# Feed-forward block of a Perceiver kernel: product order, per-tile waits and output scales applied to the weights

**Profiler page.** How to read it: one execution, slowest core, us unless ns; L and a number is a source line. 1 busy time by engine, 2 the same in 40 slices (tenths; PEclk the granted TensorE clock), 3 DMA queues, 4 the chain that set the end, 5 groups by cost and what they waited for, 6 DMA issues and landing times.

```text
span 979.1 us, 30797 instructions
## 1 busy us (share of the span) xinstructions
PE 950.7 (97%) x13287; PEld 702.6 (72%) x13287; DVE 690.5 (71%) x871; ACT 586.8 (60%) x1405; POOL 368.5 (38%) x406
## 2 busy tenths in 40 slices
PE   6999999999999999999999999988989999899998
PEld 6666666666666666666666666678977887789998
DVE  3788888888888888888888888763026564467886
ACT  5677766666666676666666666633236663336664
POOL 2354444444444444444444343330013333213332
PEclk9999999999999999999999999998989999999999
DMA  6110000010100000010001000049648998408992
GB/s 221 25 24 23 24 25 24 25 24 24 25 24 24 25 24 24 24 25 24 25 24 24 24 3 3 3 166 392 204 166 254 271 284 281 172 1 281 325 338 96
DMA packets 78297, 97.82 MB, mean 100 GB/s; under 512 B 21585, under 2 KB 56673, under 8 KB 78177
## 3 DMA queue, kind: packets, MB, share of 16 engines
q1 hardware_dynamic: 77088, 94.40, 30.0%
q10 hardware_dynamic: 1088, 1.57, 0.4%
HBM read 95.42 MB, written 0.13 MB: 98 GB/s over the span
## 4 chain that ended last, share of the span: by engine, by line
PE 89%; issue 3%; DVE 2%; POOL 2%; DMA 2%; ACT 1%; SPq 0%; ACTq 0%; DVEq 0%; POOLq 0%
PE ps L362 29%; PE ps L385 18%; PE ps L395 9%; PE ps L369 7%; PE ps L1511 6%; PE ps L1116 3%; PE ps L1015 3%; PE ps L1528 2%; PE ps L1532 2%; PE ps L1529 2%; PE ps L1105 1%; DMA m_shared_w<-in_m_sw 1%; PE ps L1107 1%; PE ps L1106 1%; POOL m_w_lo L1493 1%
## 5 line engine op out<-in xcount | busy, mean ns | idle before, releaser
L555 ACT ACTIVATE probs<-ps,x_peak 128x512 f32<-128x512 f32 (+1 forms) x400 | 269.1, 677 | 178.4 <-DVE x_peak L620 167.7
L620 DVE TENSOR_REDUCE x_peak<-ps 128x2 f32<-128x1024 f32 (+1 forms) x200 | 237.1, 1186 | 93.8 <-PE ps L385 93.8
L639 DVE STREAM_TRANSPOSE probsT<-probs 128x1024 f32<-128x1024 f32 (+1 forms) x200 | 242.9, 1215 | 13.0 <-ACT probs L555 12.2
L385 PE MATMUL ps<-keys,qT 64*32 64x512 f32 (+1 forms) x3200 | 195.5, 584 | 2.5 <-ACTq L561 1.6
L362 PE MATMUL ps<-ctxT_hi,wk_hi 128*128 128x512 f32 (+1 forms) x400 | 163.1, 408 | 0.8 <-ACT keys L545 0.8
L362 PE MATMUL ps<-ctxT_lo,wk_hi 128*128 128x512 f32 (+1 forms) x400 | 155.2, 388 | 0.0
L801 POOL TENSOR_SCALAR vals<-vals_t,x_side 128x512 f32<-128x512 f32 (+1 forms) x100 | 152.1, 1539 | 6.8 <-POOL x_totals L790 3.7
L362 PE MATMUL ps<-ctxT_hi,wk_lo 128*128 128x512 f32 (+1 forms) x400 | 154.2, 385 | 0.0
L362 PEld LDWEIGHTS ps<-ctxT_hi,wk_hi 128*128 128x128 f32 x400 | 75.4, 189 | 74.0 <-issue 39.8
L545 ACT COPY keys<-ps 128x512 f32<-128x512 f32 (+1 forms) x200 | 110.3, 577 | 28.9 <-PE ps L362 21.0
L767 POOL TENSOR_TENSOR ctxT_lo<-ctx_raw,ctxT_hi 128x512 fp32r<-128x512 f32 x48 | 61.6, 1285 | 133.5 <-ACT ctxT_hi L541 133.5
(11 more groups left out here) (258 smaller groups left out, 1308.1 us busy)
## 6 DMA issues: line engine op xcount, KB each, us to landing
m_w<-in_m_w SPq DMA_DIRECT2D x32, 1024.0 KB, 7.7
ctx_raw<-in_ctxT SPq DMA_DIRECT2D x24, 512.0 KB, 3.8
ctx_two<-in_ctxT SPq DMA_DIRECT2D x24, 512.0 KB, 4.0
ctx_one<-in_ctx SPq DMA_DIRECT2D x24, 512.0 KB, 5.0
x_shrinkT<-x_shrink SPq DMA_DIRECT2D x384, 1.0 KB, 1.7
f_h1T<-in_f_h1T SPq DMA_DIRECT2D x1, 4096.0 KB, 18.3
f_h2T<-in_f_h2T SPq DMA_DIRECT2D x1, 4096.0 KB, 27.9
m_shared_w<-in_m_sw SPq DMA_DIRECT2D x2, 1024.0 KB, 8.9
```

The costliest lines, as they stand in the source:

```text
L385: i = pe.matmul(m.ps[32 * j:32 * (j + 1), 2 * (t % 2) + odd, 0:nt * P], m.qT[rows, 4 * group + j, qs], m.keys[slot][rows, 4 * group + j, 0 ...
L555: i = act.activation(m.probs[t % 2][:, odd, 0:nt * P], m.ps[:, 2 * (t % 2) + odd, 0:nt * P], ACT.Exp, bias=m.peak[slot][:, 1, 2 * (t // 4) ...
L620: dv.tensor_reduce(m.peak[slot][:, 1, cs, t % 4], m.ps[:, 2 * (t % 2):2 * (t % 2) + 2, 0:nt * P], AX.X, ALU.min).then_inc(s["dve" if t == ...
L639: i = dv.transpose(m.probsT[slot][:, cs, 0:4 * nt, t % 4 * 32:t % 4 * 32 + 32], m.probs[t % 2][:, :, 0:nt * P].rearrange("p c (b k) -> p c ...
```

**Old kernel.**

| what | us |
|---|---|
| time, median of 3 (lowest, highest) | 978.52 (977.95, 978.70) |
| profiled execution: its time | 980.93 |
| profiled execution: its span | 979.1 |
| PE busy | 950.7 (97%) |
| DVE busy | 690.5 (71%) |
| ACT busy | 586.8 (60%) |
| POOL busy | 368.5 (38%) |
| granted TensorE clock, mean of the span | 0.993 |
| granted TensorE clock, 675 to 689 us | 0.88 |
| granted TensorE clock, 689 to 718 us | 1.00 |
| granted TensorE clock, 727 to 800 us | 0.96 |

**Reference program.**

```python
x = x + _L0_xattn_ref(_layernorm(x), ctx_1024, ...)
x = x + _L0_attn_ref(_layernorm(x), ...)
x = x + _L0_ffn_ref(_layernorm(x), ...)      # the block that is changed
x = x + _L1_xattn_ref(_layernorm(x), ctx_1024, ...)
x = x + _L1_attn_ref(_layernorm(x), ...)
x = x + _L1_ffn_ref(_layernorm(x), ...)

def _L0_ffn_ref(x, w1_w, w1_s, w2_w, w2_s, h1_w, h1_s, h2_w, h2_s, w3_w, w3_s):
    def _tlin(x, w, s):
        return jnp.einsum('bsi,oi->bso', x, w) * s
    h = silu(_tlin(x, w1_w, w1_s)) * _tlin(x, w2_w, w2_s)       # 256 -> 1024
    h = gelu(_tlin(h, h1_w, h1_s))                              # 1024 -> 1024
    h = gelu(_tlin(h, h2_w, h2_s))                              # 1024 -> 1024
    return _tlin(h, w3_w, w3_s)                                 # 1024 -> 256
```

**Patch.** TensorE now forms the four gates of a half ahead of the four up products of that half, and signals each group once instead of once per tile. The first inner layer takes its eight input tiles one by one in its first output tile, as the second did. GpSimd multiplies the output weights `w3T` (128 x 2048 values) in place with the scales `s3`, once they have landed and behind its part of the block's layer norm, and TensorE waits for that ahead of the output product. VectorE adds the output product straight to x, and the buffer `f_y` is gone.

```diff
--- before.py
+++ after.py
@@ -193,7 +193,6 @@
     m.a0_oT = m.new("a0_oT", [DK, P])
     m.at = temps
     m.hT = [m.new(f"f_hT{i}", [HB, P]) for i in range(2)]
-    m.f_y = m.new("f_y", [D])
 
     m.at = base
     m.a1_wT = [m.new(f"a1_w{x}T", [DK, HID]) for x in "qkv"]
@@ -993,30 +992,26 @@
     pe.wait_ge(s["f_up"], 32)
     pe.wait_ge(s["xnT_ready"], n("xnT_ready"))
     for half in range(2):
-        for i in range(4):
-            o = half * 4 + i
-            for k in range(DK):
-                t = pe.matmul(m.bank(2 * half)[:, i * P:(i + 1) * P], m.w1T[:, k, o * P:(o + 1) * P],
-                              m.xnT[:, k, :], start=(k == 0), stop=(k == DK - 1))
-            t.then_inc(s["f_gate_full"], 1)
-            for k in range(DK):
-                t = pe.matmul(m.bank(2 * half + 1)[:, i * P:(i + 1) * P], m.w2T[:, k, o * P:(o + 1) * P],
-                              m.xnT[:, k, :], start=(k == 0), stop=(k == DK - 1))
-            t.then_inc(s["f_up_full"], 1)
+        for w, bank, sem in ((m.w1T, 2 * half, "f_gate_full"), (m.w2T, 2 * half + 1, "f_up_full")):
+            for i in range(4):
+                o = half * 4 + i
+                for k in range(DK):
+                    t = pe.matmul(m.bank(bank)[:, i * P:(i + 1) * P], w[:, k, o * P:(o + 1) * P],
+                                  m.xnT[:, k, :], start=(k == 0), stop=(k == DK - 1))
+            t.then_inc(s[sem], 1)
     pe.wait_ge(s["f_h1"], 16)
-    pe.wait_ge(s["f_h_ready"], HB)
     for layer, (w, src) in enumerate(((m.h1T, m.hT[0]), (m.h2T, m.hT[1]))):
         if layer:
             pe.wait_ge(s["f_h2"], 16)
         for o in range(HB):
             for k in range(HB):
-                if layer and o == 0:
-                    pe.wait_ge(s["f_g_ready"], k + 1)
+                if o == 0:
+                    pe.wait_ge(s["f_g_ready" if layer else "f_h_ready"], k + 1)
                 t = pe.matmul(m.bank(4 + 2 * layer % 4 + o // 4)[:, o % 4 * P:(o % 4 + 1) * P],
                               w[:, k, o * P:(o + 1) * P], src[:, k, :], start=(k == 0), stop=(k == HB - 1))
             if o % 4 == 3:
                 t.then_inc(s["f_mid_full"], 1)
-    pe.wait_ge(s["f_down"], 16)
+    pe.wait_ge(s["f_down"], 17)
     for k in range(HB):
         pe.wait_ge(s["f_g_ready"], HB + k + 1)
         t = pe.matmul(m.bank(0)[:, 0:D], m.hT[0][:, k, :], m.w3T[:, k, :], start=(k == 0), stop=(k == HB - 1))
@@ -1027,7 +1022,7 @@
     layer_norm_scalar(act, m, s, n, 5)
     act.wait_ge(s["f_scale"], 32)
     for half in range(2):
-        act.wait_ge(s["f_gate_full"], 4 * half + 4)
+        act.wait_ge(s["f_gate_full"], half + 1)
         for i in range(4):
             o = half * 4 + i
             act.activation(m.hT[1][:, o, :], m.bank(2 * half)[:, i * P:(i + 1) * P], ACT.Silu,
@@ -1053,7 +1048,7 @@
     layer_norm_vector(dv, m, s, n, m.x[0][:, :])
     dv.wait_ge(s["f_scale"], 32)
     for o in range(HB):
-        dv.wait_ge(s["f_up_full"], o // 4 * 4 + 4)
+        dv.wait_ge(s["f_up_full"], o // 4 + 1)
         dv.wait_ge(s["f_gate_ready"], o + 1)
         dv.scalar_tensor_tensor(out=m.hT[0][:, o, :], in0=m.bank(2 * (o // 4) + 1)[:, o % 4 * P:(o % 4 + 1) * P],
                                 scalar=m.scale[:, HB + o:HB + o + 1], in1=m.hT[1][:, o, :],
@@ -1061,9 +1056,7 @@
     for c in range(2):
         first_low_parts(dv, m, s, c)
     dv.wait_ge(s["f_y_full"], 1)
-    dv.tensor_tensor(m.f_y[:, :], m.bank(0)[:, 0:D], m.s3[:, :], ALU.mult).then_inc(s["dve"], 1)
-    dv.wait_ge(s["dve"], n("dve"))
-    dv.tensor_tensor(m.x[1][:, :], m.x[0][:, :], m.f_y[:, :], ALU.add).then_inc(s["dve"], 1)
+    dv.tensor_tensor(m.x[1][:, :], m.x[0][:, :], m.bank(0)[:, 0:D], ALU.add).then_inc(s["dve"], 1)
     dv.wait_ge(s["dve"], n("dve"))
     dv.sem_inc(s["ffn_done"], 1)
 
@@ -1300,6 +1293,10 @@
     gp.wait_ge(s["x0_added"], 1)
     for i in range(RING):
         gp.memset(m.ctx_one[i][:, :, D:W], 1.0)
+    gp.wait_ge(s["f_scale"], 32)
+    gp.wait_ge(s["f_down"], 16)
+    gp.tensor_tensor(m.w3T[:, :, :], m.w3T[:, :, :], m.s3[:, :].unsqueeze(1).to_broadcast([P, HB, D]),
+                     ALU.mult).then_inc(s["f_down"], 1)
     for c in range(2):
         low(c)
     gp.memset(m.negm1[:, :], 3e38)
```

**After the run.** The kernel needs nearly the same time, 0.23% less.

| what | before | after |
|---|---|---|
| median time, runs taken side by side, us | 980.07 | 977.25 |
| lowest, highest, us | 977.95, 981.84 | 975.33, 980.86 |
| ratio (95% interval) | | 0.9977 (0.9969 to 0.9984) |
| profiled execution: its time, its span, us | 980.93, 979.1 | 980.61, 978.0 |
| first gate product to end of VectorE's addition, us | 42.09 | 39.89 |

The kernel is 0.23% faster: 2.25 us, with an interval of 1.6 to 3.0 us (the ratio's bounds times 980). The medians lie 2.8 us apart, and single executions of the kernel before lie up to 3.9 us apart, those of the kernel after up to 5.5 us. The profiled execution of after is one of its longer ones.

What follows compares the result with a forecast made beforehand. TensorE was taken to bound the block, with gains only at its two ends: 1.3 + 0.6 - 0.1 = 1.8 us, giving 976.7 us. No range was given beyond a slower case of 981.6 us.

Steps and rivals of the forecast that it cites:

- The front of the feed-forward block: Ahead of the first inner layer, TensorE's whole 1.3 us wait for the last of eight hidden tiles counted as won.
- The order of the gates: In the gate and up products, the new order adds little: VectorE's second half cannot begin before the up products end.
- The tail: At the block's end, a 0.44 us multiplication and 0.60 us addition become one 0.44 us addition from PSUM: 0.6 us won.
- GpSimd's multiplication: Scaling the output weights takes about 5.5 us on GpSimd, free from 678.8 to 719.6 us, so off the path.
- The charge of 0.1 us: Around 679 to 684 us, GpSimd's added work may slow VectorE a little, put at 0.1 us.
- The sum: Over the block's two ends, 1.3 + 0.6 - 0.1 = 1.8 us gained.
- faster and the same: For the whole kernel, a gain so close to 0.2% (1.96 us) that both outcomes are about equally likely.
- the blocks behind only move with the change: After this block, later loads and blocks follow its end and should move with it, giving 976.7 us.
- The slowdown that the prediction named: In the block behind, clock left at 0.90 instead of 0.96 adds 4.9 us to its 73 us, giving 981.6 us.

**Why the prediction was right, and where its terms were off.**

"The block" is here the time from the first gate product to the end of VectorE's addition to x: 42.09 us before, 39.89 us after.

**The front of the feed-forward block.** The prediction counted the 1.3 us in which TensorE waited for the last of eight hidden tiles as won, once the first inner layer takes its tiles one by one. That was the right step, a little too small. TensorE now goes from the last up product straight into the inner layers, and these take 28.59 us where they took 28.82: a start after a standstill had cost another 0.23 us. With only these waits changed, and the old order of products and the old output scaling kept, the block went from 42.09 to 40.52 us, which is 1.57 us. Tiles five to eight came in time because VectorE makes one about every 0.26 us, while TensorE has four products of 0.22 us to do first.

**The order of the gates.** The prediction gave it almost nothing, since VectorE cannot begin its second half before the up products end. With only the order changed the block took 42.07 instead of 42.09 us, TensorE still waited 1.3 us, and the kernel's ratio was 1.0001 (0.9992 to 1.0009). With everything changed except the order the block took 39.89 us, the same as with it.

**The tail.** A multiplication of 0.44 us and an addition of 0.60 us became one addition, which was put at 0.44 us and took 0.43; 0.6 us were predicted and 0.63 us measured, also with only the output scaling changed. A part of it, 0.17 us, is that the new addition reads PSUM: the old one read two SBUF buffers and took 0.59 us, next to GpSimd's subtraction (720.63 to 722.00 us), while the new one ran wholly beside the same subtraction in 0.42 us. The company of GpSimd made the old one slow: earlier in the same execution, at 653.85 us, an addition of two SBUF buffers of that shape took 0.42 us with GpSimd idle. The Trainium skill, SBUF — State Buffer, section "SBUF: two separate sides", says that a VectorE instruction with two SBUF inputs can be locked out by a GpSimd instruction that reads SBUF; the three additions agree with that.

**GpSimd's multiplication.** The prediction put it at about 5.5 us, off the path, with GpSimd free from 678.8 us, and charged 0.1 us for VectorE being slowed. It took 4.52 us and began only at 682.2 us, since the weights had not landed before: a wait that the prediction did not see, and which cost nothing with the output product at 716 us. VectorE's tiles were not slowed: the four beside the multiplication took 1.13 us, the four without it 1.13 us. They read one operand from PSUM, and by the same section of the Trainium skill, SBUF — State Buffer, they would not be held up. The charge of 0.1 us is the term that was wrong: no such cost showed.

**The sum, and the rest of the kernel.** 1.8 us were predicted for the block, and 2.20 us were measured there: 1.57 at the front, 0.63 at the tail. The main cause of the gain is the shorter block, above all TensorE's wait ahead of the first inner layer: with this wait put back and all else changed, the block took 41.44 us instead of 39.89, and the kernel 1.0006 of the time before instead of 0.9977. The kernel as a whole gained 2.25 us (1.6 to 3.0), which agrees with the block. The prediction held faster and the same, with 0.2% as the line between them, to be about equally likely; the line lies inside the measured interval of 0.16 to 0.31%, so the runs do not settle on which side of it the kernel is.

**That the blocks behind only move with the change** agrees with the median time of the whole change, but it does not hold in single executions, nor for every part of the change (see below). Every profiled execution has stretches of half clock, which add up to 1.7, 3.4 or 5.1 us of clock not granted at a place: at 668 to 680 us in all of them, at 723 to 734 us in all but one, and in one at 848 to 852 us. How long they are differs between kernels whose block is the same. In the profiled execution after the change the blocks behind took back 0.85 us of the 2.20 us. The slowdown that the prediction named, the next block at 0.90 of the clock, did not come: in the profiled execution the 73 us from 725 us on had 0.98, against 0.96 before, and the mean clock of the timed runs is 0.994 in both kernels.

**What stays open.** With only the waits changed the block was 1.57 us shorter but the kernel took 1.3 us more (0.1 to 2.5), with a mean clock of 0.992, 0.002 below that of the kernel before. Among runs of the same kernel 0.002 of clock goes with about 1.2 us, so the clock accounts for less than half of the missing 2.9 us, and where the rest went is not shown. Nor is it shown why that kernel had the half clock more often, and the one with only the output scaling changed (0.996) more rarely. The Trainium skill, TensorE: Matmul & The Clock Gate, section "What's actually happening", says that the gate's window runs freely and does not start anew with the kernel, which would make the place of a stretch vary between executions; the profiles agree in that kernels with equal blocks had different stretches. Filling TensorE's standstill ahead of the next block's first scores with six spare products, on top of the change, did not end the half clock: in its profile it was at 730 to 734 us instead of 725 to 730, and the ratio, 0.9974, agrees with the 0.9977 without them.

**What to carry to other kernels.**

Where a product waits for all tiles of its operand although it takes them one by one, wait for each tile inside the first output tile: in the block the gain was the standstill plus the cost of starting anew (1.3 + 0.23 us here), and the order of the products that feed it matters only if it moves what ends last. A scale of output columns can be put on the weights by an idle engine long before; look when the weights land. When a change is worth 0.2%, judge it by the length of the changed stretch in the profile beside the time, since the time of the rest moved by as much here.

**What the runs showed of the hardware.**

- The granted clock fell to half in stretches of some microseconds although TensorE never stood still for more than 1.9 us around them: at 725 to 730 us of the kernel after, behind a standstill of 1.79 us. The same standstill does not always bring it: in the kernel with only the output scaling changed the clock stayed at 1.00 behind 1.79 and 1.87 us.
- In the kernel after, scores of 128x512 started every 0.43 us at half clock and every 0.23 us at the full one.
- A first group of products behind a standstill took 0.23 us longer than the later ones (0.68 against 0.45 us for four gate products, 28.82 against 28.59 us for the inner layers).
- An addition of two SBUF buffers (128x256) took 0.42 us with GpSimd idle and 0.59 us beside GpSimd's subtraction; with one operand in PSUM it took 0.42 us beside the same subtraction.
- Two kernels with blocks of 41.46 and 41.44 us differ by 2.3 us in time (ratios 0.9983 and 1.0006), with mean clocks of 0.996 and 0.994 over about a dozen runs each. Whether that is scatter or belongs to the kernels is not shown.
- Filling a standstill of 1.79 us down to 0.45 us left, in the one execution that was profiled, a stretch of half clock 5 us later, behind the next standstill of 1.88 us.
